# A decoder layer on one core: a fourth fp32 slot ahead of the main expert slots

### Which function is being tuned?

```python
x = x + attention(layernorm(x), w_qkv, w_proj)          # 2048 tokens, 512 wide
x = x + wkv(w, u, k=layernorm(x), v=ctx)                # 16 sequences of 128
n = layernorm(x)
scores = n @ Wg.T                                       # 8 experts, top 2, softmax of the two
for e in range(8):
    h = silu(n @ W1[e].T) * (n @ W2[e].T)               # 512 -> 352
    y = y + weight[:, e] * (h @ W3[e].T)                # 352 -> 512
x = x + y
```

### What does the change do?

A fourth early slot is added. It holds 128 rows of the second expert, again from the first twelve tiles; its table column, its count and the thresholds that count slots are moved accordingly. The pieces in which the weights of the first two experts are loaded and split are no longer four equal ones but two of W1/W2 and two of W3, so that the first half holds all that the gate and up products need. The later experts keep equal pieces. The remaining rows of the first slots are loaded ahead of the first row identifiers (`slot_rows_in` starts the two experts at different columns), and the first main slot's ScalarE copy waits for a different semaphore. The written-out order of each engine around the last tiles is rearranged; much of it is other calls in another order, of which the part on TensorE and GpSimd is shown in full and the end of the one on VectorE.

```diff
-EARLY = 3
+EARLY = 4
+FIRST = 3
...
+        cut = (0, W12 // 2, W12, W12 + (WE - W12) // 2, WE)
+        even = tuple(q * WQ for q in range(5))
         turn_of = ((2, 3, 0, 1), (0, 1, 2, 3))
...
-            eng.tensor_tensor(wexp[:, e, 1, q * WQ:(q + 1) * WQ], wraw[:, q * WQ:(q + 1) * WQ],
-                              wexp[:, e, 0, q * WQ:(q + 1) * WQ].bitcast(F32), ALU.subtract).then_inc(wlo_ok[q % 2], 1)
+            eng.tensor_tensor(wexp[:, e, 1, cut[q]:cut[q + 1]], wraw[:, cut[q]:cut[q + 1]],
+                              wexp[:, e, 0, cut[q]:cut[q + 1]].bitcast(F32), ALU.subtract).then_inc(wlo_ok[q % 2], 1)
...
+            split_o(14)
             enter(9)
             y_rows(12)
-            split_o(14)
             enter(10)
             add_ctx(13)
             gather_early(0)
             y_rows(13)
-            add_ctx(14)
             gather_early(1)
             split_o(15)
+            add_ctx(14)
+            y_rows(14)
             gather_early(2)
             enter(11)
-            y_rows(14)
             add_ctx(15)
             enter(12)
+            gather_early(3)
             y_rows(15)
-            scatter_early(0)
             enter(13)
             enter(14)
+            scatter_early(0)
             enter(15)
             scatter_early(1)
             first_gather()
+            second_gather()
             scatter_early(2)
-            second_gather()
             third_gather()
+            scatter_early(3)
...
-                a = 2 * half * WQ
-                sp.dma_start(wraw[:, a:a + 2 * WQ], w_moe[e][:, a:a + 2 * WQ]).then_inc(wraw_in[half], 16)
+                pieces = cut if e < 2 else even
+                a, b = pieces[2 * half], pieces[2 * half + 2]
+                sp.dma_start(wraw[:, a:b], w_moe[e][:, a:b]).then_inc(wraw_in[half], 16)
...
                 sp.wait_ge(wlo_ok[1], 2 * (e - 1) + half + 1)
+                if e == 2:
+                    sp.wait_ge(s["m_y" if half else "m_gu"], EARLY)
                 load_half(e, half)
 
             def load_second(half):
                 if half == 0:
-                    sp.wait_ge(s["m_gu"], EARLY)
+                    sp.wait_ge(s["m_gu"], FIRST)
                     sp.wait_ge(wlo_ok[0], 2)
                     sp.wait_ge(wlo_ok[1], 2)
                 else:
-                    sp.wait_ge(s["m_y"], EARLY)
+                    sp.wait_ge(s["m_y"], FIRST)
                 load_half(1, half)
 
             def first_rows():
                 sp.wait_ge(s["entry_out"], 32 * 11)
-                sp.dma_start(first[:], slot_rows[:, 0:EARLY]).then_inc(s["first_in"], 16)
+                sp.dma_start(first[:, 0:FIRST], slot_rows[:, 0:FIRST]).then_inc(s["first_in"], 16)
+                sp.dma_start(first[:, FIRST:], slot_rows[:, 16:16 + EARLY - FIRST]).then_inc(s["first_in"], 16)
...
-                n = B - EARLY if e < 1 else B
+                n = B - (FIRST, EARLY - FIRST, 0)[min(e, 2)]
...
             def early_gate_up(j):
-                for half in range(2):
-                    pe.wait_ge(wraw_in[half], 16)
+                pe.wait_ge(wraw_in[0], 16 * (j // FIRST + 1))
...
                 pe.wait_ge(s["e_h"], j + 1)
+                pe.wait_ge(wraw_in[1], 16 * (j // FIRST + 1))
...
             score(15)
+            proj_o(14)
+            turn_prob(15, 0)
             turn_y(12)
-            turn_prob(15, 0)
-            proj_o(14)
             turn_prob(15, 1)
             turn_prob(15, 2)
+            turn_kn(14)
             turn_prob(15, 3)
             values_01(15)
             values_at(15, 2)
+            count_picks()
+            values_at(15, 3)
             turn_x3(12)
-            values_at(15, 3)
+            early_x(0)
+            gate(12)
             turn_y(13)
-            gate(12)
-            early_x(0)
-            count_picks()
-            turn_kn(14)
             early_gate_up(0)
             early_x(1)
             proj_o(15)
-            rank(4)
             turn_x3(13)
             early_gate_up(1)
             turn_kn(15)
+            rank(4)
+            gate(13)
             early_turn_h(0)
-            gate(13)
             early_x(2)
-            early_down(0)
             turn_y(14)
             early_gate_up(2)
             turn_x3(14)
-            early_turn_h(1)
             gate(14)
             turn_y(15)
+            early_turn_h(1)
             rank(5)
-            early_down(1)
+            early_x(3)
+            early_down(0)
             turn_x3(15)
             gate(15)
+            early_turn_h(2)
             rank(6)
-            early_turn_h(2)
+            early_down(1)
             totals()
+            early_gate_up(3)
             early_down(2)
             main_x()
+            early_turn_h(3)
             main_gate_up()
+            early_down(3)
...
                     act.wait_ge(s["m_xT"], k + 1)
-                    wait_prev(act, s["m_gu"], k)
+                    if isinstance(k, int) and k == EARLY:
+                        act.wait_ge(s["v_ps"], B)
+                    else:
+                        act.wait_ge(s["m_gu"], k)
...
             slots_per_expert()
-            slot_table()
             first_id()
             rest_of(dve, 1, 0)
+            early_h(3)
             low_x(EARLY)
             second_id()
+            third_id()
             rest_of(dve, 1, 1)
-            third_id()
+            slot_table()
             rest_of(dve, 1, 2)
+            main_h()
             rest_of(dve, 1, 3)
-            main_h()
...
-    ahead = np.where(np.arange(NE) < 1, 384, 0)
+    ahead = np.where(np.arange(NE) < 1, 128 * FIRST, np.where(np.arange(NE) < 2, 128 * (EARLY - FIRST), 0))
```

More of the change, by code:

```diff
@@ L222, in split_next @@
                     for q in (2 * half, 2 * half + 1):
-                        a = q * WQ
-                        hi = wexp[:, bass.ds(other, 1), 0, a:a + WQ].rearrange("p o n -> p (o n)")
-                        lo = wexp[:, bass.ds(other, 1), 1, a:a + WQ].rearrange("p o n -> p (o n)")
+                        a, b = even[q], even[q + 1]
+                        hi = wexp[:, bass.ds(other, 1), 0, a:b].rearrange("p o n -> p (o n)")
+                        lo = wexp[:, bass.ds(other, 1), 1, a:b].rearrange("p o n -> p (o n)")
                         if eng is nc.scalar:
-                            nc.scalar.activation(hi, wraw[:, a:a + WQ], ACT.Copy).then_inc(s["whi_ok"], 1)
+                            nc.scalar.activation(hi, wraw[:, a:b], ACT.Copy).then_inc(s["whi_ok"], 1)
                         elif q % 2 == (eng is nc.gpsimd):
                             eng.wait_ge(s["whi_ok"], 4 * nxt + q + 1)
-                            eng.tensor_tensor(lo, wraw[:, a:a + WQ], hi.bitcast(F32), ALU.subtract).then_inc(wlo_ok[q % 2], 1)
+                            eng.tensor_tensor(lo, wraw[:, a:b], hi.bitcast(F32), ALU.subtract).then_inc(wlo_ok[q % 2], 1)
+        cut = (0, W12 // 2, W12, W12 + (WE - W12) // 2, WE)
+        even = tuple(q * WQ for q in range(5))
         turn_of = ((2, 3, 0, 1), (0, 1, 2, 3))
@@ L288, in enter @@
                 if e == 11:
-                    pool.wait_ge(s["first_in"], 16)
+                    pool.wait_ge(s["first_in"], 32)
                 pool.wait_ge(s["dest_ok"], g + 1)
@@ L514, in _ @@
             first_rows()
+            ctx_in(14)
+            ctx_rows_in(15)
             x2_to_out(12)
             x3_to_rows(12)
-            ctx_in(14)
-            ctx_rows_in(15)
             x2_to_out(13)
@@ L1028, in split_hi @@
                 act.wait_ge(wraw_in[q // 2], 16 * e + 16)
-                nc.scalar.activation(wexp[:, e, 0, q * WQ:(q + 1) * WQ], wraw[:, q * WQ:(q + 1) * WQ], ACT.Copy).then_inc(s["whi_ok"], 1)
+                nc.scalar.activation(wexp[:, e, 0, cut[q]:cut[q + 1]], wraw[:, cut[q]:cut[q + 1]], ACT.Copy).then_inc(s["whi_ok"], 1)
             def early_xhi(j):
@@ L1120, in moe @@
                     act.wait_ge(s["m_xT"], k + 1)
-                    wait_prev(act, s["m_gu"], k)
+                    if isinstance(k, int) and k == EARLY:
+                        act.wait_ge(s["v_ps"], B)
+                    else:
+                        act.wait_ge(s["m_gu"], k)
                     nc.scalar.activation(xnT_hi[:].rearrange("p k n -> p (k n)"), t0[:], ACT.Copy).then_inc(s["m_xhi"], 1)
             ratios(13)
+            split_hi(0, 2)
             over_old(13)
@@ L1128, in _ @@
             exps(15, 1)
+            rstd_2(14)
+            exps(15, 2)
             take_prob(15, 0)
-            exps(15, 2)
+            exps(15, 3)
             take_prob(15, 1)
-            exps(15, 3)
             rstd_3(12)
             take_prob(15, 2)
+            take_kT(14)
+            take_prob(15, 3)
             invert_den(13)
-            take_prob(15, 3)
             take_x3(12)
-            rstd_2(14)
-            split_hi(0, 2)
+            invert_sums(15)
             early_xhi(0)
-            invert_sums(15)
-            rstd_3(13)
-            split_hi(0, 3)
             take_o(15)
```

(88 more changed lines are left out.)

### What did one profiled run look like?

How to read it: one execution, slowest core, us unless ns; L and a number is a source line. 1 busy time by engine, 2 the same in 40 slices (tenths; PEclk the granted TensorE clock), 3 DMA queues, 4 the chain that set the end, 5 groups by cost and what they waited for, 6 DMA issues and landing times.

```text
span 657.1 us, 15276 instructions
## 1 busy us (share of the span) xinstructions
PE 599.3 (91%) x4551; PEld 506.2 (77%) x4552; DVE 452.7 (69%) x948; ACT 375.4 (57%) x858; POOL 286.9 (44%) x274
## 2 busy tenths in 40 slices
PE   3999999999999999999978874999999999999980
PEld 2777787878877787888856543899999999999970
DVE  4675889999989999989999975353535453544430
ACT  4666788887788778877787852242415332424210
POOL 1222133321344433335664454274756574748331
PEclk9999999999999999999999966999999999999996
DMA  8700020112111131112143145665656583844432
GB/s 315 293 2 1 34 65 34 49 50 65 46 54 50 50 94 73 49 50 66 35 134 128 50 116 140 192 150 142 145 148 148 144 217 67 218 76 82 78 51 29
DMA packets 26767, 64.50 MB, mean 98 GB/s; under 512 B 5328, under 2 KB 5328, under 8 KB 24656
## 3 DMA queue, kind: packets, MB, share of 16 engines
q1 hardware_dynamic: 17328, 44.19, 19.7%
q0 software_dynamic: 9392, 19.70, 16.1%
HBM read 45.24 MB, written 18.78 MB: 97 GB/s over the span
## 4 chain that ended last, share of the span: by engine, by line
PE 81%; issue 5%; DVE 4%; DMA 4%; POOL 2%; ACT 2%; SPq 0%; POOLq 0%; DVEq 0%; ACTq 0%
PE qk_ps L542 12%; PE qk_ps L544 11%; PE qk_ps L543 11%; PE t L548 7%; PE att L629 4%; PE vp L542 4%; PE vp L544 4%; PE vp L543 4%; PE att L542 3%; PE att L543 3%; PE att L544 3%; PE att L634 3%; PE att L621 3%; PE qk_ps L548 2%; PE att L640 2%
## 5 line engine op out<-in xcount | busy, mean ns | idle before, releaser
L542 PE MATMUL qk_ps<-wbig,xnT_hi 128*128 (+2 forms) x400 | 146.3, 366 | 10.9 <-issue 5.0
L544 PE MATMUL qk_ps<-wbig,xnT_lo 128*128 (+2 forms) x400 | 139.6, 349 | 0.0
L543 PE MATMUL qk_ps<-wbig,xnT_hi 128*128 (+2 forms) x400 | 139.5, 349 | 0.0
L542 PEld LDWEIGHTS qk_ps<-wbig,xnT_hi 128*128 128x128 f32 x400 | 76.2, 191 | 18.4 <-issue 14.1
L544 PEld LDWEIGHTS qk_ps<-wbig,xnT_lo 128*128 128x128 f32 x400 | 76.2, 191 | 5.9
L543 PEld LDWEIGHTS qk_ps<-wbig,xnT_hi 128*128 128x128 f32 x400 | 76.6, 191 | 4.1
L261 POOL TENSOR_TENSOR yT<-num,rden 128x512 f32<-128x512 f32 x16 | 21.1, 1321 | 126.1 <-issue 112.3
L913 ACT ACTIVATE scratch<-att,nb 128x128 f32<-128x128 f32 x256 | 73.4, 393 | 2.7 <-DVE nb L1304 2.7
L1118 ACT ACTIVATE kA<-qk_ps 128x352 f32<-128x352 f32 x34 | 15.7, 463 | 89.2 <-PE qk_ps L544 89.2
L1625 DVE TENSOR_TENSOR qT<-qk_ps,kA 128x352 f32<-128x352 f32 x34 | 17.8, 524 | 70.0 <-ACT kA L1118 70.0
L369 POOL DMA_INDIRECT y_out<-o_sb,ids_out x34 | 54.7, 1608 | 5.7 <-issue 4.9
(11 more groups left out here) (198 smaller groups left out, 1503.9 us busy)
## 6 DMA issues: line engine op xcount, KB each, us to landing
wraw<-w_moe SPq DMA_DIRECT2D x16, 1088.0 KB, 5.3
vT<-ctxT SPq DMA_DIRECT2D x16, 256.0 KB, 2.7
ctx_rows<-ctx SPq DMA_DIRECT2D x16, 256.0 KB, 2.9
y_out<-xres SPq DMA_DIRECT2D x16, 256.0 KB, 2.1
x3n_rows<-x3n SPq DMA_DIRECT2D x16, 256.0 KB, 2.0
xres<-x SPq DMA_DIRECT2D x2, 1536.0 KB, 13.9
scratch<-w_qkv SPq DMA_DIRECT2D x4, 512.0 KB, 7.4
scratch<-w_qkv SPq DMA_DIRECT2D x1, 1024.0 KB, 10.4
```

The lines of the kernel that those rows point to most:

```text
L542: pe.matmul(dst, hi[:, k, :], w_hi, start=first, stop=False)
L543: pe.matmul(dst, hi[:, k, :], w_lo, start=False, stop=False)
L544: return pe.matmul(dst, lo[:, k, :], w_hi, start=False, stop=last)
```

### How long did it take before?

| what | value |
|---|---|
| time, median of 3 runs | 658.33 us (657.77 to 658.89) |
| profiled execution, its own time | 658.8 us |
| its span in the profile | 657.1 us |
| TensorE matmul busy over the span | 599.3 us (91%) |
| VectorE, ScalarE, GpSimd busy | 452.7, 375.4, 286.9 us |
| TensorE busy, 420 to 600 us | 180.0 of 180.0 us |
| TensorE busy, 330 to 420 us | 68.03 of 90 us |
| granted TensorE clock, 390 to 395 and 400 to 405 us | 0.50 and 0.50 of full speed |
| granted TensorE clock, 415 to 600 us | 1.00 |

### What did the forecast say?

TensorE's full pipeline of main slots was taken as the bound, set by their start and number. Terms -6.67 + 2.5 + 2 - 1.3 = -3.5 us gave 654.8 us, range 651.5 to 659.0.

### Faster or slower?

The kernel now needs 0.75% more time.

With the change the kernel takes 665.08 us (662.12 to 670.36) where the kernel before takes 659.25 us (657.00 to 666.03) beside it. The ratio is 1.0075, with a 95% interval of 1.0050 to 1.0101: slower by about 4.9 us by this ratio (the two medians lie 5.8 us apart). The profiled execution took 666.38 us, its span is 664.4 us.

The account below looks back on a forecast made before the run.

Parts of the forecast that it names:

- One main slot less, 6.67 us: Main slots on TensorE: moving 128 rows of the second expert out leaves 30 of 31, removing 6.67 us.
- Gate and up products hidden in the 7.01 us wait for gathered rows: New slot's products, 4.9 us at the mixed clock, put in TensorE's wait before the first main slot, adding nothing.
- Last down products 2.5 us: New slot's last down products, behind the first main matmuls in a full TensorE pipeline, cost about 2.5 us.
- The clock gives back 1.3 us: At the first main matmuls, a busier TensorE keeps more of its clock, worth 1.3 us.
- The other order costs 2 us: One older down group pushed behind the last ranking on TensorE; first main slot starts some 2 us later.
- The loop goes at TensorE's pace whatever stands ahead of it: Loop of main slots: TensorE's pipeline has no idle time, so one slot costs 6.67 us.
- The way to the other side: Before the main slots: clock stays at half, slots start 6 us later, last down products 4.7 us, about 662 us; slower 0.13.

### Why was the prediction wrong?

The prediction was 3.5 us less; the kernel took about 4.9 us more. The slot does what was said of it, and even more. Two costs that the prediction did not have, or had at a fraction, took it all back. Three things can be had or not: the fourth slot, the rearranged lists, and equal counts in two waits of GpSimd's loop. Seven of the eight combinations were measured, as ratios to the kernel before (the slot goes with the uneven pieces in every row, and so do the rearranged lists; what the pieces do by themselves was not measured):

| fourth slot | lists | counts of the two waits | ratio (95%) |
|---|---|---|---|
| no | old | different | 1 |
| no | old | equal | 1.0064 (1.0029 to 1.0100) |
| no | rearranged | different | 1.0166 (1.0108 to 1.0223) |
| yes | old | different | 0.9919 (0.9888 to 0.9950) |
| yes | old | equal | 0.9976 (0.9948 to 1.0004) |
| yes | rearranged | different | 0.9997 (0.9956 to 1.0039) |
| yes | rearranged | equal (the change) | 1.0075 (1.0050 to 1.0101) |

Dividing rows that differ in one thing only (each quotient is uncertain by some 0.4 to 0.6%): the slot gives 0.8 to 1.7%, the lists cost 0.8 to 1.7%, the equal counts cost 0.6 to 0.8%. Followed from the kernel before to the changed one: slot -0.8% (5.3 us), equal counts +0.6% (3.8 us), lists +1.0% (6.5 us), together +0.75% (4.9 us). **The main cause of the measured outcome is this pair: the rearranged lists use up the slot's gain, and the equal counts, whose effect on the instructions the diff does not show, make the rest, so that with two different counts the changed kernel measured 0.9997.**

- **One main slot less, 6.67 us: right in size, with a wrong count.** The loop has 33 slots instead of 34, where 30 and 31 had been said, and one was 6.7 us of a full TensorE. With the slot, the old lists and two different counts the kernel took 5.3 us less.
- **Gate and up products hidden in the 7.01 us wait for gathered rows: right.** They stand from 400.29 to 405.3 us, and 0.18 us of the wait is left. Their 4.9 us had been called a price at a mixed clock; the three such groups of the kernel before took 4.90 us each at a granted clock of 1.00 (350 to 375 us), and the new one 4.98.
- **Last down products 2.5 us: right.** They took 2.74 us at full clock.
- **The clock gives back 1.3 us: right in kind at the first main slot, and lost again.** The granted clock is 1.00 from 400 to 410 us, where the kernel before had 0.50 to 405 and 0.54 from there to 410 (TensorE busy 8.80 of these 10 us after, 4.59 before), and the first main matmuls stand 0.16 us apart, where ten had stood 0.29 us apart. But TensorE then waited 4.09 us for the slot table, the clock was 0.52 from 420 to 425 us, and the first matmuls of the loop were 0.29 us apart again.
- **The other order costs 2 us: wrong, it costs 5 to 11.** This term was worked out as TensorE's time for the one down group that moves behind the last ranking, and for the first main slot alone, which came 4.2 us later. Two things were not priced. The lists change for all engines, from about 331 us on: tile 15's output projection is 6.1 us late and its last `yT` 6.6 us, long before the new slot's work (381 us). And SyncE's queue waits for the third early down group before it loads weights, with the row identifiers of the next slots behind that load: it started at 407.87 instead of 396.82 us, so the loop's first transposition is 9.3 us late. The rearranged lists without the slot show the same lateness (projection at 360.87, last `yT` at 385.27, the loop at 421.83 us) and cost 1.66%. The waits that stand out on TensorE were not the cause one by one: with the slot table written earlier its wait of 4.09 us went, the next one was 3.52 us, and the loop's first result was multiplied by its weights no sooner (431.79 and 431.81 us); with one transposition that had waited 2.94 us put behind the last tile's, that tile was as late as ever. With the last tile's maxima on VectorE and two of its transpositions on TensorE put ahead, its projection came 1.3 us sooner and its last `yT` 0.5 us. Which of the moved calls hold the last tile stays open, and SyncE's wait was read from the traces and not varied alone.
- **The loop goes at TensorE's pace whatever stands ahead of it: wrong, and with the order's cost this made the sign.** TensorE was busy all through the loop before, so the prediction took it for the only limit. But there was a second chain of nearly the same length. One buffer takes each slot's result; VectorE fills it (it weighs the result), GpSimd's indirect DMA adds it to the output, and VectorE may fill it again when that has landed. In the kernel before, the scatter started 1.54 us after the weighing began in the mean, landed 4.97 us after that, and the next weighing began 0.22 us behind: 6.7 us, as long as a slot on TensorE. VectorE's wait for the landed scatter said so before the change: all 33 waits ended with the landing, 47.7 us in total.
- **What made that chain longer** is a number. The gather's wait for `k + (2 - EARLY)` became, with four early slots, a wait for `k - 2`, as the scatter's wait already was. In the trace, 30 of 33 rounds then have an EVENT_SEMAPHORE of 17 ns in the line of the scatter's wait, an instruction of its own, where an ALU_OP of 32 ns had stood in every round. GpSimd's idle time between the small instruction ahead of a scatter and the scatter rose from 0.16 to 0.51 us, weighing to scatter from 1.54 to 1.75 us in the mean, and the distance of the loop's slots (from the second on) from 6.68 to 6.80 us. Over 31 such distances that is some 3.6 us. Not all of the 0.35 us came through: the time from a scatter to the next weighing fell from 5.18 to 5.06 us, so a little slack had been there. The chain that ended last turned from TensorE, 81% of the span, to the scatters, 21% (here it is followed back over 45% of the span only). In the changed kernel with the count shifted by one, and nothing else, the distance was 6.70 us, the idle time 0.16 us and TensorE's share 82%; and in the kernel before, with nothing changed but that its two waits were made equal, the idle time was 0.51 us, the scatters took 22% of the span in the chain, and the time rose by 0.64%.

That a scatter's record tells little of its length is seen in the same numbers: the instruction takes 1.61 us on GpSimd, and its data have landed, so that the buffer is free, 4.97 us after its start (kernel before, in the mean).

The way to the other side that the prediction named was a clock that stays at half in front of the main slots, groups that end only at about 410 us, and 662 us in all. The groups ended at 407.84 us, near the time named, but by another way: the clock was 0.66 from 395 to 400 us and full from 400 to 420, and the last tile had come 6 us late.

### What carries over to other kernels?

An engine that is busy all the time is not the only limit of a loop: look for a second chain through a single buffer, add up its round, and where an engine waits a little for it in every slot, as VectorE did here (1.4 us in the mean), count on little slack. Where a constant sets what a loop waits for, compare the instructions that the traces before and after show in the line of each wait, and the idle time ahead of each instruction on the engine that waits: here equal counts changed both, though no line of the diff touches them. A change that also rearranges the lists of every engine holds two changes: price the lists by when the last tile's work starts on each engine, and measure them alone. When a group moves back, ask which queues wait for it and what stands behind that wait: here it was SyncE's weight load, with the next row identifiers behind it.

### What did the runs show of the hardware?

Where a wait stands as an instruction of its own ahead of a small GpSimd instruction and an indirect DMA, the DMA comes 0.51 us (the median of a run) after the small instruction, in all six kernels here with that form, and 0.16 us after it in the four with the other: 0.35 us more in the median round. The loop's round grew by less, by 0.10 to 0.14 us with the fourth slot and by 0.23 us in the kernel before. The extra time shows behind the small instruction, though the wait stands ahead of it; why there was not measured. It is little beside a round of 6.7 us, and shows in the time because the round of the scatters was nearly as long as TensorE's.
